# Routing a mixture-of-experts layer in two halves, with 20 routed jobs per half instead of 23

**Trace summary.** How to read it: one execution, slowest core, us unless ns; L and a number is a source line. 1 busy time by engine, 2 the same in 40 slices (tenths; PEclk the granted TensorE clock), 3 DMA queues, 4 the chain that set the end, 5 groups by cost and what they waited for, 6 DMA issues and landing times.

```text
span 1620.5 us, 31349 instructions
## 1 busy us (share of the span) xinstructions
PE 1417.0 (87%) x10792; PEld 1104.7 (68%) x10792; DVE 1136.2 (70%) x2292; ACT 1017.0 (63%) x1765; POOL 944.1 (58%) x742
## 2 busy tenths in 40 slices
PE   5689899999996799999999999677999999999700
PEld 4678788888784566666666666576877888888500
DVE  7767666667885688888777777576776666788522
ACT  3145478888784477777777777313656888878500
POOL 3168878405761388888555555534887850377176
PEclk9999999999998699999999999758999999999955
DMA  9801256556662555555444443000115655566522
GB/s 261 268 31 43 83 182 203 170 159 192 198 202 90 187 154 168 152 152 164 134 140 135 138 147 106 9 1 23 41 43 186 210 182 157 177 200 200 150 78 74
DMA packets 244701, 226.53 MB, mean 140 GB/s; under 512 B 31808, under 2 KB 188736, under 8 KB 244544
## 3 DMA queue, kind: packets, MB, share of 16 engines
q1 hardware_dynamic: 179584, 166.83, 32.6%
q0 software_dynamic: 16384, 33.59, 7.5%
q10 hardware_dynamic: 48576, 24.12, 5.0%
HBM read 85.34 MB, written 90.70 MB: 109 GB/s over the span
## 4 chain that ended last, share of the span: by engine, by line
PE 39%; issue 10%; POOL 8%; ACT 5%; DVE 4%; DMA 1%; POOLq 0%; DVEq 0%; ACTq 0%; SPq 0%
PE psum L851 5%; POOL x_slots L652 5%; PE psum L832 5%; PE psum L866 3%; PE psum L313 3%; ACT ret_absed L1001 2%; PE psum L315 2%; PE psum L314 2%; PE psum L296 2%; PE psum L295 2%; PE psum L294 2%; PE psum L906 2%; POOL ring L663 2%; PE psum L239 2%; DVE ret_f L1115 1%
## 5 line engine op out<-in xcount | busy, mean ns | idle before, releaser
L663 POOL DMA_INDIRECT ring<-y_slots,slot x256 | 282.9, 1105 | 302.1 <-DMA y_slots<-ffn_y_rows 201.6
L652 POOL DMA_INDIRECT x_slots<-ffn_xn,slot x256 | 320.6, 1252 | 148.9 <-issue 77.4
L598 DVE TENSOR_TENSOR ffn_h_lo<-ffn_h,ffn_h_hi 128x1024 fp32r<-128x1024 f32 x248 | 303.9, 1225 | 8.6
L385 ACT ACTIVATE ffn_h<-psum,ffn_bias_up 128x512 f32<-128x512 f32 x368 | 236.1, 682 | 6.0
L588 DVE TENSOR_TENSOR ffn_x_lo<-psum,ffn_x_hi 128x512 fp32r<-128x512 f32 x124 | 85.7, 691 | 204.9 <-ACT ffn_x_hi L367 204.6
L1261 POOL TENSOR_TENSOR ret_ssum<-ret_ssum,ret_power 128x32 f32<-128x32 f32 x32 | 174.3, 5446 | 42.6 <-DVE ret_ssum L1169 42.3
L1001 ACT ACTIVATE ret_absed<-ret_masked 128x1536 f32<-128x1536 f32 x128 | 190.1, 1485 | 1.5 <-PE psum L866 0.4
L1145 DVE TENSOR_TENSOR ret_masked<-psum,ret_mask 128x512 f32<-128x512 f32 x256 | 174.2, 681 | 24.0 <-PE psum L832 18.6
L596 DVE CAST ffn_h_hi<-ffn_h 128x1024 fp32r<-128x1024 f32 x248 | 171.7, 692 | 8.3 <-PE psum L315 8.1
L995 ACT ACTIVATE ret_masked<-psum 128x256 f32<-128x256 f32 x256 | 96.9, 380 | 106.1 <-DVE ret_masked L1145 105.6
L313 PE MATMUL psum<-ffn_h_hi,ffn_w_down 128*128 128x512 f32 x368 | 152.4, 414 | 6.4 <-issue 5.9
(11 more groups left out here) (155 smaller groups left out, 3066.2 us busy)
## 6 DMA issues: line engine op xcount, KB each, us to landing
qk_copies<-ret_parts SPq DMA_DIRECT2D x128, 256.0 KB
ret_qk<-qk_copies SPq DMA_DIRECT2D x32, 1024.0 KB
ffn_xj<-x_slots SPq DMA_DIRECT2D x92, 256.0 KB
ffn_w_up<-w_hi SPq DMA_DIRECT2D x92, 256.0 KB
ffn_w_up<-w_lo SPq DMA_DIRECT2D x92, 256.0 KB
y_slots<-ffn_y_rows ACTq DMA_DIRECT2D x92, 256.0 KB
x_slots<-ffn_y_rows SPq DMA_DIRECT2D x46, 256.0 KB, 3.7
x_slots<-ffn_xn,slot POOLq DMA_INDIRECT x256, 2.6
```

What stands on the lines that cost most here:

```text
L385: act.activation(h[2 * (n % 2) + c // 2][:, (c % 2) * JOB:(c % 2 + 1) * JOB], up_ps[c % UP_RING], ACT.Gelu_apprx_tanh, bias=bias[:, c:c + ...
L598: dve.tensor_tensor(h_lo[s][:], buf[:], h_hi[s][:].bitcast(F32), ALU.subtract).then_inc(lo_done, 1)
L652: pool.indirect_dma_start(m["x_slot_rows"][half], slots_of(half, k), xn[:, half * HALF + k // 2, :], None)\
L663: pool.indirect_dma_start(ring[:, k % G_RING, :], None, m["y_slot_rows"][half], slots_of(half, k % BLOCKS))\
```

**Timings so far.**

| | us |
|---|---|
| median of 3 runs | 1620.58 (1619.23 to 1622.03) |
| the profiled execution's own time | 1622.3 |
| its span in the profile | 1620.5 |
| busy TensorE / VectorE / ScalarE / GpSimd | 1417.0 / 1136.2 / 1017.0 / 944.1 |

**Reference program.**

```python
def _moe_forward(x, Wfc_s, bfc_s, Wproj_s, bproj_s, Wr, Wfc, bfc, Wproj, bproj):
    xf = x.reshape(Bb * Tt, C)                                   # 8192 x 128
    shared = new_gelu(xf @ Wfc_s + bfc_s) @ Wproj_s + bproj_s    # hidden 512
    probs = jax.nn.softmax(xf @ Wr, axis=-1)                     # 8 experts
    topk_p, topk_i = jax.lax.top_k(probs, 2)
    topk_p = topk_p / jnp.sum(topk_p, axis=-1, keepdims=True)
    gate = jnp.zeros((N, N_EXPERTS)).at[jnp.arange(N)[:, None], topk_i].add(topk_p)
    for e in range(N_EXPERTS):
        routed += (new_gelu(xf @ Wfc[e] + bfc[e]) @ Wproj[e] + bproj[e]) * gate[:, e:e + 1]
    return (shared + routed).reshape(Bb, Tt, C)
...
x = x + 0.5 * ffn(layernorm(x))
x = x + retention(layernorm(x))          # 32 sequences of 256, 16 heads
x = x + 0.5 * ffn(layernorm(x))
```

**Patch.** The rows are routed by halves. Before the jobs only the first half (8 tiles) is normalised, scored and placed; the second half's statistics, normalisation, turns, logits, choice, counts and slots are laid between the jobs of the layer, on the same engines, at fixed job numbers: turns and logits in jobs 3 to 11, counts in job 16, placement in job 18, and the VectorE steps of the routing in jobs 14, 15, 17 and 19 to 21. The statistics' power function is done by GpSimd between scatters of the first half; the normalisation of the second half moves from VectorE to ScalarE.

The rows of an expert are counted in grains of 256. An expert's whole pairs of grains fill jobs of 512 as before; an odd grain shares a "pair" job with another expert's odd grain, with two sets of weights and matmuls of 256 columns. A half then needs 20 jobs, the first 4 of its numbers being pair jobs, each followed by three whole ones; a layer has 56 jobs instead of 62. Up weights have three buffers instead of two, down weights two instead of one; the third and the second lie in the space of the first half's normalised rows and wait for the first half's scatter and shared turns.

In the first layer the first weights and the first half's clears are loaded and stored first, and the experts' weights are rounded and split beside the shared jobs 5 to 13. Nothing but the placement of buffers changes in the retention layer. Cut to its core, with the plain renames and the middle of the placement left out:

```diff
@@ -30,8 +30,11 @@
 BLOCKS = TOKENS // P
 HALF = BLOCKS // 2
 TILES = TOKENS // JOB
-MOST = TOKENS // JOB
-HALF_JOBS = MOST + NE - 1
+GRAIN = JOB // 2
+MOST = TOKENS // 2 // GRAIN
+PAIR_JOBS = NE // 2
+HALF_JOBS = -(-(TOKENS // GRAIN + NE - 1) // 2)
+ENTRIES = HALF_JOBS + PAIR_JOBS
 JOBS = 2 * HALF_JOBS
 LN_EPS = 1e-5
 RMS_EPS = float(np.finfo(np.float32).eps)
@@ -39,32 +42,64 @@
 UP_RING, G_RING = 3, 8
 PAIRS = HEADS // 2
 QUADS, A_RING = HEADS // 4, 2
-ROUTE, PLACE = 15, 34
+ROUTE, PLACE = 12, 42
+HALF_TILES = TILES // 2
+UP_SETS, STAGES = 3, 3
+TURN_AT, SPLIT_AT, COUNT_AT, PLACE_AT = 3, 4, 16, 18
+ROUTING_STEPS = {14: 7, 15: 7, 17: 1, 19: 12, 20: 12, 21: 12}
 CAUSAL = 3 * P
 ROW = 2 * HID
-SHARED_FIRST = 16
 
 C_ID, C_BEFORE, C_IOTA = 0, P, 2 * P
 C_LOWER = C_IOTA + NE
 C_FULL = C_LOWER + NE * NE
-C_JOB = C_FULL + MOST
-C_SAME = C_JOB + HALF_JOBS
-C_END = C_SAME + 2 * P
+C_EVEN = C_FULL + MOST
+C_ENTRY = C_EVEN + PAIR_JOBS
+C_END = C_ENTRY + 2 * ENTRIES
 
 
 def job_order():
 
     shared = [("shared", t) for t in range(TILES)]
-    routed = [("routed", j) for j in range(JOBS)]
-    order = [shared + routed, shared[:SHARED_FIRST] + routed + shared[SHARED_FIRST:]]
-    jobs, routed_before, shared_before = [], 0, 0
+    pairs, whole = ([[("routed", HALF_JOBS * half + k) for k in ks] for half in range(2)]
+                    for ks in (range(PAIR_JOBS), range(PAIR_JOBS, HALF_JOBS)))
+    order = list(shared)
+    for half in range(2):
+        for i, pair in enumerate(pairs[half]):
+            order += [pair] + whole[half][3 * i:3 * i + 3]
+        order += whole[half][3 * PAIR_JOBS:]
+    assert sorted(order) == sorted(shared + pairs[0] + whole[0] + pairs[1] + whole[1])
+    jobs, routed_before, shared_before, sets_before = [], 0, 0, 0
     for layer in range(2):
-        for at, (kind, k) in enumerate(order[layer]):
-            jobs.append({"n": len(jobs), "layer": layer, "routed": kind == "routed", "k": k, "half": k // HALF_JOBS if kind == "routed" else None,
-                         "first": at == 0, "last": at == len(order[layer]) - 1, "ordinal": routed_before if kind == "routed" else shared_before})
-            routed_before += kind == "routed"
-            shared_before += kind == "shared"
+        for at, (kind, k) in enumerate(order):
+            routed = kind == "routed"
+            pair = routed and k % HALF_JOBS < PAIR_JOBS
+            sets = range(sets_before, sets_before + (2 if pair else 1 if routed else 0))
+            entry = ENTRIES * (k // HALF_JOBS) + (2 * (k % HALF_JOBS) if pair else k % HALF_JOBS + PAIR_JOBS)
+            jobs.append({"n": len(jobs), "layer": layer, "routed": routed, "k": k, "half": k // HALF_JOBS if routed else None,
+                         "first": at == 0, "last": at == len(order) - 1, "ordinal": routed_before if routed else shared_before,
+                         "pair": pair, "sets": sets, "entry": entry})
+            routed_before += routed
+            shared_before += not routed
+            sets_before += len(sets)
     return jobs
+
+
+def set_users(jobs):
+
+    return {s: (job, i) for job in jobs for i, s in enumerate(job["sets"])}
+
+
+def down_schedule(jobs):
+
+    users, slots, last = set_users(jobs), {}, -1
+    for s, (job, i) in sorted(users.items()):
+        free = users[s - 2][0]["n"] + 2 if s >= 2 else 0
+        at = min(max(job["n"], free, last + (i > 0)), job["n"] + 1)
+        assert at >= free
+        slots.setdefault(at, []).append(s)
+        last = at
+    return slots
 
 
...
+    again = m["placed"]("ffn_again", m["region"])
+    w_up = [again("w_up2", [P, 2, HID], F32R)]
+    w_down = [sb("w_down0", [P, 2, HID], F32R), again("w_down1", [P, 2, HID], F32R)]
+    big_odd = again("big1", [P, 4 * JOB])
+    w_up = [sb(f"w_up{i}", [P, 2, HID], F32R) for i in range(2)] + w_up
+    big_even = m["placed"]("ffn_big", m["region"] + 4 * (BLOCKS * P + 6 * HID))("big0", [P, 4 * JOB])
...
 
-    def up_weights_at(ordinal):
-
-        return 48 * (ordinal // 2 + 1)
+    def up_weights_at(s):
+
+        return 48 * (s // UP_SETS + 1)
+
+    def norms_over(layer):
+
+        return {"scattered": 16 * BLOCKS * (layer + 1), "turned": JOBS * layer + TILES * layer + HALF_TILES}
 
     def gathers(layer, half):
...
-            if e == 1:
-                sp.dma_start(x[:, 6 * SUB:, :], m["x_dram"][:, 6 * SUB:, :]).then_inc(loaded_x[2], 16)
-        sp.wait_ge(preset, 2)
-        for t in range(JOBS):
-            at = SUB * (t % HALF_JOBS)
-            sp.dma_start(m["x_slots"][t // HALF_JOBS][:, at:at + SUB, :], y_rows[:]).then_inc(cleared, 16)
+        sp.dma_start(x[:, 2 * SUB:HALF, :], m["x_dram"][:, 2 * SUB:HALF, :]).then_inc(loaded_x[1], 16)
+        sync_weights(sp, 0)
+        sync_clear(sp, 0)
+        sp.dma_start(x[:, HALF:, :], m["x_dram"][:, HALF:, :]).then_inc(loaded_x[2], 16)
+        for e in range(1, STAGES):
+            sync_weights(sp, e)
+        sync_clear(sp, 1)
+        for e in range(STAGES, EX):
+            sync_weights(sp, e)
...
     def place_up(sp, job):
 
-        ordinal = job["ordinal"]
-        sp.wait_ge(table_done, job["layer"] + 1)
-        e = sp.value_load(table[0:1, job["k"]:job["k"] + 1], min_val=1, max_val=NE)
-        if ordinal >= 2:
-            sp.wait_ge(gelu_done, CH * (routed_jobs[ordinal - 2]["n"] + 1))
-        for i, part in enumerate((w_hi, w_lo)):
-            sp.dma_start(w_up[ordinal % 2][:, i, :].bitcast(F32), part[:, ds(e, 1), 0:HID].squeeze(1).bitcast(F32))\
-              .then_inc(up_ready[ordinal % 2], 16)
-        sp.dma_start(bias_up[ordinal % 2][:], biases[:, ds(e, 1), 0:CH].squeeze(1)).then_inc(up_ready[ordinal % 2], 16)
-
-    def sync_jobs(sp, layer, half):
+        sp.wait_ge(table_done, 2 * job["layer"] + job["half"] + 1)
+        for at, s in enumerate(job["sets"]):
+            e = sp.value_load(table[0:1, job["entry"] + at:job["entry"] + at + 1], min_val=1, max_val=NE)
+            if s >= UP_SETS:
+                sp.wait_ge(gelu_done, CH * (users[s - UP_SETS][0]["n"] + 1))
+            if s % UP_SETS == 2:
+                sp.wait_ge(scattered[0], norms_over(job["layer"])["scattered"])
+                sp.wait_ge(x_turned, norms_over(job["layer"])["turned"])
...
+    def score_rows(pe, layer, t):
+        pe.wait_ge(xf_done, TILES * layer + t + 1)
+        if t == HALF_TILES:
+            pe.wait_ge(route, PLACE * 2 * layer + ROUTE + 3)
+        for j in range(SUB):
+            cols = slice((SUB * (t % HALF_TILES) + j) * NE, (SUB * (t % HALF_TILES) + j + 1) * NE)
+            last = pe.matmul(logits_ps[:, cols], xf[t % 2 if t < HALF_TILES else 1][:, j * P:(j + 1) * P], wr[:], start=True, stop=True)
+        last.then_inc(logits_done, 1)
+
...
+    def place_rows(pe, q):
+        chosen, ahead = chosen_of(q), ahead_of(q)
+        pe.wait_ge(route, PLACE * q + ROUTE + 2)
+        pe.matmul(total_ps, ones[0:BLOCKS, :], counts[0:BLOCKS, :], start=True, stop=True).then_inc(totalled, 1)
+        pe.matmul(turn_ps, before, chosen.rearrange("p e c -> p (e c)"), start=True, stop=False)
+        pe.matmul(turn_ps, ones[0:BLOCKS, :], ahead.rearrange("p e c -> p (e c)"), start=False, stop=True).then_inc(placed, 1)
+
...
-            last.then_inc(xn_turned, 1)
-
...
             if t:
-                route_logits(t - 1)
-        route_logits(TILES - 1)
-        place()
+                score_rows(pe, layer, t - 1)
+        score_rows(pe, layer, HALF_TILES - 1)
+        count_rows(pe, 2 * layer)
+        place_rows(pe, 2 * layer)
+
+    def tensor_between(pe, layer, i):
+        t = HALF_TILES + i - TURN_AT
+        if HALF_TILES <= t - 1 < TILES:
+            score_rows(pe, layer, t - 1)
+        if HALF_TILES <= t < TILES:
+            turn_rows(pe, layer, t)
+        if i == COUNT_AT:
+            count_rows(pe, 2 * layer + 1)
+        if i == PLACE_AT:
+            place_rows(pe, 2 * layer + 1)
+
+    def shares(job):
+
+        return [slice(i * GRAIN, (i + 1) * GRAIN) for i in range(2)] if job["pair"] else [slice(0, JOB)]
 
     def tensor_jobs(pe, layer):
         def turn(job):
 
             if job["routed"]:
                 pe.wait_ge(x_loaded[job["ordinal"] % 2], 16 * (job["ordinal"] // 2 + 1))
+            else:
+                pe.wait_ge(xn_done, SUB * (TILES * layer + job["k"] + 1))
             for j in range(SUB):
                 rows = xj[job["ordinal"] % 2][:, j, :] if job["routed"] else xn[:, SUB * job["k"] + j, :]
                 last = pe.transpose(t_ps[:, j * P:(j + 1) * P], rows, ident)
@@ -279,40 +356,39 @@
         def up(job):
             n = job["n"]
             pe.wait_ge(x_lo_done, n + 1)
-            if job["routed"]:
-                par = job["ordinal"] % 2
-                pe.wait_ge(up_ready[par], up_weights_at(job["ordinal"]))
-                parts = (w_up[par][:, 0, :], w_up[par][:, 1, :])
-            else:
-                parts = (w_hi[:, 0, 0:HID], w_lo[:, 0, 0:HID])
+            for s in job["sets"]:
```

(228 more changed lines are left out.)

418 lines of the change are left out of this document (220 added, 198 removed).

**Forecast.** In both FFN layers, TensorE in the jobs and the scatter that routed jobs wait for were taken to set the end. The terms -79 + 16 - 14 - 24 + 28 = -73 us gave 1548 us, range 1515 to 1578.

**Effect.** New time over old: 1.0413, so slower.

| | median, us |
|---|---|
| before | 1620.69 (1619.23 to 1622.03, 8 runs) |
| after | 1687.72 (1683.17 to 1691.15, 8 runs) |
| ratio | 1.0413, interval 1.0401 to 1.0425 |

What follows compares the result with a forecast made beforehand.

Steps and rivals of the forecast that it cites:

- routed jobs near 172: First layer: scatters start near 52 us and routed turns near 172 instead of 196.4, a gain of 24 us.
- 14 us earlier in the second layer: Second layer: routed jobs start about 14 us earlier because the scatter they wait for starts earlier, -14 us.
- the power steps: Between the scatters: eight steps wait for statistics VectorE makes once per job, giving back about 14 us.
- load: Shared and pair jobs, loaded with routing and splits, lose TensorE's pace: 2 us on 112 jobs, near 1770 us, chance 0.03.
- The head of the layers: Before the jobs: routing only half the rows there starts the scatter about 28 us earlier, near 52 us in layer one.
- The new wait: Second half's first job in each layer: stalls about 14 us for its scatter with TensorE idle, +28 us in all.
- Twelve fewer jobs for -79 us: Routed stretches: 12 routed jobs removed at 6.6 us each, -79 us.
- pair jobs for +16 us: Sixteen pair jobs: shorter matmuls and a second set of down-weight copies on ScalarE cost 1 us each, +16 us.

**Why the prediction was wrong, and where it was right.**

The forecast was 1548 us, faster; the kernel took 1687.7 us, 4.1% slower than before. The main cause is one ordering that the change made: in the shared jobs, ScalarE normalises a tile of the second half only after VectorE has computed its shift at the end of the same job. The next job's GELU and high part stand behind that on ScalarE, and VectorE waits for the high part. The two engines then take turns (a ring), and TensorE is drawn in where its logits wait for ScalarE's copy. With the same work but the normalisation one job later, and two buffers for the shift, the kernel took 1576.1 us instead of 1687.7: the ring costs 112 us. With the normalisation given back to VectorE it took 1577.2 us. With ScalarE's copy for the logits moved to the start of a job, which cuts only TensorE's arm of the ring, it took 1657.5 us, so that arm is 30 us of it.

1. *The step that failed: "routed jobs near 172", and 14 us earlier in the second layer.* The forecast took the scatter to be what ends last while the shared jobs run as fast as before, and its sum had no term for their pace. In fact the 16 shared jobs took 182 us in the first layer and 183 in the second, 110 before, and the first routed job began at 230 us in the first layer, 30 us after the last transfer of the scatter had started. Eight of the jobs with routing between them took 12 to 18 us in the second layer, where a job had taken 6.5. The prediction did see that the power steps wait for statistics made once per job, and named the loss of pace as the way to be slower, but by load: 2 us on each of 112 jobs, near 1770 us, at a chance of 0.03. Load it was not, since the same work in another order is 112 us faster. The forecast should have followed, for one job, who waits for whom across VectorE, ScalarE and TensorE, as it did for GpSimd.

2. *The head of the layers: right.* The scatter was to start near 52 us in the first layer and began at 54.2 (before: 91.1). The retention layer and the second layer's head together took 583 us, 31 less than before; 28 were forecast. With the ring cut the first half's scatter took 114 to 116 us against 99 before, where 14 us more were forecast for the power steps between the transfers (with the ring it took 145), and the first routed job of the first layer began at 175.2 us, against a forecast of 172 and 196.4 before.

3. *The new wait: right in kind, in size partly by luck.* The second half's first job was to stall about 14 us in each layer. TensorE waited 12.9 us for its load in the first layer and 13.9 in the second, since the slots are ready only behind the VectorE steps laid in the job numbered 21 and the scatter behind them takes 95 us (1345 to 1440 us). But the forecast's own terms do not give 14: slots 41 us into the routed stretch and 99 us of scatter, less 134 us for twenty jobs, are 6 us. In the second layer the slots came after 57 us, the scatter took 95, its last landing and the load 5, and the twenty jobs 143, which gives the 14.

4. *Twelve fewer jobs for -79 us, pair jobs for +16 us: the second size was wrong.* The routed stretches became only 5 and 7 us shorter. Twelve jobs at the 6.46 us of an undisturbed one are 78 us, the two stalls give back 27, and 78 - 27 - 12 = 39 us is what the pair jobs and the routing steps among them cost, where the forecast had 16. Both were tried on the kernel with the ring cut (1576.1 us): with the split matmuls made whole it took 1578.4 us, and with 14 of the 16 second down-weight copies left out instead 1575.0 us, so neither alone is the price. In both TensorE still stops for the rows' low part, 6.9 and 8.1 us in the 122 us of the second half, against 0.2 us in 142 before the change; what makes that part late stays open.

5. *The sum without the ring.* The forecast sum with 23 us more for point 4 gives -50 us; the kernel with the ring cut is 46 us faster than its runs of before (1621.84 - 1576.10). So apart from points 1 and 4 the forecast's model was that of the change with the ring taken out, and the 1576.1 us lie inside its range of 1515 to 1578, if only just.

**What to carry to other kernels.**

When work is laid between the steps of a pipeline, follow one step of it round all the engines: a producer at the end of an engine's job and its consumer at the end of another's same job, with the next job's first steps behind the consumer, make the engines take turns, though VectorE and ScalarE were only a third busy here. Let the consumer lag one job behind, with two buffers, and look again at the waits that guarded the single buffer. In the waits, the sign is two engines that name each other as what they waited for, with long single waits (up to 10.7 us here), while the busy shares of all engines fall together. What told order from load was the same work in another order.

**What was not expected of the hardware.**

The idle time in the ring also cost clock. In the second layer's shared jobs the granted clock was 0.73 with the ring and 1.00 with it cut. In each of the long rounds TensorE idled for about 6 us before the logits. In the one shown above it then ran nine of the next twelve up matmuls at half clock, 1.2 GHz: their starts are 0.43 us apart from 1208.24 on, as against 0.23 us once the clock is full again, so these nine take about 1.7 us more, inside the ring itself. From the time line of TensorE (start, length, what):

```profile
1210.59 0.63 PE L370 MATMUL psum<-ffn_x_hi,w_hi 128*128 128x512 f32 x1
1211.02 0.63 PE L371 MATMUL psum<-ffn_x_lo,w_hi 128*128 128x512 f32 x1
...
1211.80 0.39 PE L370 MATMUL psum<-ffn_x_hi,w_hi 128*128 128x512 f32 x1
1212.03 0.39 PE L371 MATMUL psum<-ffn_x_lo,w_hi 128*128 128x512 f32 x1
```

That the clock falls back to 1.2 GHz when TensorE has been idle is in the Trainium skill (TensorE: Matmul & The Clock Gate, "Part 1: The HAM clock gate"), and the trace agrees, with a granted clock of 0.73 in the stretch with these idle times and of 1.00 in the one without.
